# Scores behind the first half of PV, and FFN corrections further back among the V units

**Profile.** The page is one execution under the profiler, slowest core; times in us unless marked ns, Lnnn a source line. Parts: engine busy times, 40 slices in busy tenths (PEclk is TensorE's granted clock), DMA queues, the critical chain, the costliest instruction groups (busy, mean ns, idle before and its releaser), DMA issues.

```text
span 278.0 us, 4228 instructions; the slowest of 8 cores (276.2 to 278.3 us)
## 1 busy us (share of the span) xinstructions
PE 264.0 (95%) x1282; PEld 118.5 (43%) x1282; DVE 163.7 (59%) x284; ACT 150.1 (54%) x257; POOL 182.6 (66%) x134
## 2 busy tenths in 40 slices
PE   7769999999899999999999999999999999999991
PEld 2324444444343443444444444444444444444461
DVE  0003233037667788876967858778687686722454
ACT  3000001252434155787786877877878678774572
POOL 8997000015741307999999798797797977978551
PEclk9999999999999999999999999999999999999997
DMA  6999999999991333574596584675766864451145
GB/s 152 153 151 173 159 176 159 184 240 250 331 206 21 57 64 65 99 115 123 114 182 188 115 225 124 167 191 109 209 174 130 173 169 84 120 101 75 39 123 216
DMA packets 61269, 41.05 MB, mean 148 GB/s; under 512 B 52010, under 2 KB 52266, under 8 KB 61248
## 3 DMA queue, kind: packets, MB, share of 16 engines
q1 hardware_dynamic: 54640, 27.66, 42.8%
q0 software_dynamic: 6464, 13.00, 25.6%
q10 hardware_dynamic: 144, 0.13, 0.1%
HBM read 28.62 MB, written 8.39 MB: 133 GB/s over the span
## 4 chain that ended last, share of the span: by engine, by line
PE 81%; DVE 7%; DMA 5%; ACT 3%; issue 1%; POOL 1%; DVEq 0%; ACTq 0%; POOLq 0%
PE PB L414 37%; PE PB L427 19%; PE PB L256 13%; DMA WV<-wvP 5%; PE PB L377 5%; PE PB L246 3%; DVE PB L512 3%; PE PB L248 2%; DVE M L515 2%; ACT p L665 2%; PE PB L319 1%; POOL XT L773 1%; DVE ST L579 0%; DVE ring L576 0%; PE PB L388 0%
## 5 line engine op out<-in xcount | busy, mean ns | idle before, releaser
L414 PE MATMUL PB<-VH,pt 128*128 128x512 bf16 x512 | 113.3, 379 | 0.0
L414 PEld LDWEIGHTS PB<-VH,pt 128*128 128x128 bf16 x512 | 49.8, 98 | 60.6 <-issue 0.9
L256 PE MATMUL PB<-WV,XT 128*128 128x512 bf16 x256 | 57.1, 379 | 4.1 <-DMA WV<-wvP 2.5
L427 PE MATMUL PB<-WEFF,x1t 128*128 128x512 bf16 x240 | 53.9, 379 | 0.0
L665 ACT ACTIVATE p<-PB,NM 128x2048 bf16<-128x2048 f32 x16 | 31.5, 1969 | 23.2 <-DVE NM L519 23.2
L805 POOL TENSOR_TENSOR ring<-ring,BVB 128x1024 f32<-128x1024 f32 x16 | 37.6, 2351 | 4.3 <-DMA ring<-x 4.3
L512 DVE SCALAR_TENSOR_TENSOR PB<-KB,QC,PB 128x2048 f32<-128x2048 bf16 x16 | 37.6, 2349 | 4.6 <-PE PB L377 4.6
L817 POOL TENSOR_TENSOR ring<-ring,VT 128x1024 f32<-128x1024 f32 x16 | 37.7, 2354 | 3.3 <-POOL VT L813 3.3
L256 PEld LDWEIGHTS PB<-WV,XT 128*128 128x128 bf16 x256 | 24.4, 98 | 35.2 <-issue 6.9
L825 POOL TENSOR_TENSOR ring<-ring,BB 128x1024 f32<-128x1024 f32 x16 | 37.6, 2352 | 2.4
L822 POOL TENSOR_SCALAR ring<-ring,R,NM 128x1024 f32<-128x1024 f32 x16 | 19.1, 1196 | 30.1 <-ACT x1b L689 30.1
(11 more groups left out here) (83 smaller groups left out, 218.6 us busy)
## 6 DMA issues: line engine op xcount, KB each, us to landing
out<-ring SPq DMA_DIRECT2D x15, 512.0 KB, 2.8
ring<-x POOLq DMA_DIRECT2D x8, 512.0 KB, 52.5
ring<-x SPq DMA_DIRECT2D x8, 512.0 KB, 4.8
XT<-xP POOLq DMA_DIRECT2D x15, 256.0 KB, 27.2
WEFF<-WT POOLq DMA_DIRECT2D x8, 256.0 KB, 42.0
WV<-wvP POOLq DMA_DIRECT2D x7, 256.0 KB, 19.5
WQK<-wqkP POOLq DMA_DIRECT2D x2, 288.0 KB, 25.2
stg<-xP SPq DMA_DIRECT2D x1, 512.0 KB, 4.7
```

What stands on the lines that cost most here:

```text
L256: return te.matmul(bank(VBANK[u]), XT[:, o:o + 128], WV[:, (n * ND + c) * 512:(n * ND + c + 1) * 512], start=(c == 0), stop=(c == ND - 1))
L414: ins = te.matmul(bank(4 + n), PT[i % 4][:, c * 128:(c + 1) * 128], VH[:, c * D + n * 512:c * D + (n + 1) * 512], start=(c == 0), stop=(c ...
L427: ins = te.matmul(bank(6 + n), X1T[i % 4][:, c * 128:(c + 1) * 128], WEFF[:, c * D + n * 512:c * D + (n + 1) * 512], start=(c == 0), stop= ...
```

**Old kernel.**

| what | before |
|---|---|
| time, median of 3 runs | 281.12 us (280.16 to 281.86) |
| the profiled execution: its time, span of the slowest core | 280.4 us, 278.3 us |
| TensorE matmul busy (span of the page 278.0 us) | 264.0 us, 95% |
| GpSimd, VectorE, ScalarE busy | 182.6, 163.7, 150.1 us |
| chain that ended last, share of TensorE | 81% |
| smax: first pass L512, reduction L515, each | 2349 ns, 2292 ns |
| y_half L535, z_half L559, each | 751 ns, 692 ns |
| granted TensorE clock, 8 cores | 0.993 to 0.998 |

**Reference program.**

```python
q = einsum('bsd,pd->bsp', x, w_q) + b_q          # 129 columns
k = einsum('bsd,pd->bsp', x, w_k) + b_k
v = einsum('bsd,ed->bse', x, w_v) + b_v          # 1024 columns
k_full = concat([k_0, k]);  v_full = concat([v_0, v])
attn = softmax(q @ k_full.T)
x = layernorm(x + (x + attn @ v_full))
W_eff = W + up_aux @ (lora_up @ (lora_down @ down_aux))
x = layernorm(x + (x @ W_eff.T + b))
```

**Patch.** On TensorE each correction pair stands further back among the V units (the third behind unit 31), and in each cycle but that of tile 2 the scores of tile i+2 stand between the two halves of PV; in tile 2's cycle they stand behind both. VectorE's order follows, and the sums of tile i+2 (`row_sum`) go to the end of the cycle. PV of tile 0 waits for its banks and its last V chunk one by one.

```diff
                 if i >= 1:
                     te.wait_ge(v_y, 2 * (i - 1) + n + 1)
                 else:
-                    v_moved(29)
-                    v_moved(31)
+                    v_moved(29 + n)
                 for c in range(NT):
+                    if i == 0 and c == NT - 1:
+                        v_moved(30 + n)
                     ins = te.matmul(bank(4 + n), ...
@@ TensorE
             for u in range(18, 22):
                 vunit(u)
+            vunit(22)
             ct_pair(0)
-            vunit(22)
             vunit(23)
+            vunit(24)
             ct_pair(1)
-            vunit(24)
             vunit(25)
+            vunit(26)
             scores(1)
-            for u in range(26, 30):
+            for u in range(27, 32):
                 vunit(u)
             ct_pair(2)
-            vunit(30)
-            vunit(31)
             for i in range(NT):
-                if i + 2 < NT:
+                pv(i, 0)
+                if i + 2 < NT and i != 2:
                     scores(i + 2)
-                pv(i, 0)
                 if i < 2:
                     ct(6 + i)
                 pv(i, 1)
+                if i == 2:
+                    scores(i + 2)
                 if 2 <= i < NT - 2:
                     ffn(i - 2, 0)
                     ffn(i - 2, 1)
@@ VectorE
             for i in range(NT):
-                if i + 2 < NT:
+                y_half(i, 0)
+                if i + 2 < NT and i != 2:
                     smax(i + 2)
-                y_half(i, 0)
                 if i < 2:
                     weff(6 + i)
                 y_half(i, 1)
                 mean1(i)
-                if i + 2 < NT:
-                    row_sum(i + 2)
+                if i == 2:
+                    smax(i + 2)
                 if 2 <= i < NT - 2:
                     z_half(i - 2, 0)
                     z_half(i - 2, 1)
                     mean2(i - 2)
+                if i + 2 < NT:
+                    row_sum(i + 2)
```

**After the run.** Run time went up by 1.2%.

The changed kernel takes 284.39 us (median of 11 runs, 282.30 to 285.54), the kernel before 280.46 us in the same comparison: ratio 1.0122, 95% interval 1.0091 to 1.0152, so by the ratio 3.4 us slower (2.6 to 4.3); the two medians lie 3.9 us apart. The profiled execution took 282.3 us, the span of its slowest core is 279.9 us.

What follows compares the result with a forecast made beforehand. TensorE was taken to set the pace from the late V units on. Tile 5's scores and tile 3's first PV half, done near 127.5 instead of 125.4, gave +2.1 us: 283.2 us forecast, range 280.2 to 285.2.

Steps and rivals of the forecast that it cites:

- At most 1.8 us of waits can go: TensorE's waits for the exponential, 1.4 us ahead of the FFN corrections and 0.4 us ahead of scores, are all that can vanish.
- VectorE's order is what moves, and GpSimd's residual can hold up the exponential: On VectorE the residual half now precedes the maximum pass; tiles 0 to 2 are shorter than GpSimd's work on a tile.
- Scores of tile 5 start near 126.6: Tile 2's residual at 117.0, then halves and mean 1.9, tile 4's maximum pass 4.9, and 2.65 us to these scores.
- 0.3 in the residual: GpSimd takes 9.8 us from starting tile 0's normalised rows at 107.3 to finishing tile 2's residual at 117.0.
- 0.2 in the two halves and their mean: VectorE's work on tile 2 between its residual and the maximum pass of tile 4, put at 1.9 us.
- 0.3 from the maximum to the scores: The stretch from the maximum of tile 4 to the start of tile 5's scores, put at 2.65 us.
- The sum, scores of tile 5 after against before, is +2.1 us: Tile 5's scores end near 127.5; before, they and the first PV half of tile 3 were done by 125.4.
- The matmuls stay the same: TensorE's matmuls were taken as unchanged, adding no term to the sum; only VectorE's order was said to move.
- The later cycles neither lose nor recover it: Later cycles, bound by TensorE, were claimed to leave the +2.1 us from the early cycles as it is.
- With the residual of tile 2 over 3 us earlier it comes out at 279.3 us: The stated other outcome: GpSimd's residual lands over 3 us earlier than summed, and only the 1.8 us of waits go.

**Why the prediction was right.**

The main cause: the change let the maximum pass of tile 4 wait for GpSimd's residual of tile 2, which made TensorE stand idle 3.0 us ahead of the scores of tile 5, and behind that idle stretch TensorE's granted clock fell to 0.50 on five of eight cores. With GpSimd finishing that residual ahead of the bias of tile 0, and all else as changed, the kernel took 280.06 us, 0.9959 of the kernel before (0.9916 to 1.0002) where the change stood at 1.0122. The forecast had the first half of this cause and not the second, and its sum came as near as it did partly by luck: one part was 0.8 us too large, and another of 1.67 us was missing.

- *At most 1.8 us of waits can go.* Right. The waits of 0.94 and 0.45 us at the correction pairs vanished; those of the scores in the early tiles went from 0.25 + 0.19 to 0.39 us.
- *VectorE's order is what moves, and GpSimd's residual can hold up the exponential.* Right, and shown: VectorE waited 4.43 us for the residual of tile 2. Counted in the time of the core that the forecast was read from (its scores of tile 0 began 1.26 us later: 63.84 against 62.58), GpSimd began on tile 0 at 106.98 (forecast 107.3), and the residual of tile 2 was done at 116.73 (117.0).
- *Scores of tile 5 start near 126.6.* They started at 125.80 by the same count. The 0.8 us lie in three terms read a little too long, 0.3 in the residual, 0.2 in the two halves and their mean (117.25 - 115.58 = 1.67, forecast 1.9) and 0.3 from the maximum to the scores (122.19 to 124.54 = 2.35, forecast 2.65), and in the adding up: 117.0 + 1.9 + 4.9 + 2.65 is 126.45 and not 126.6. A gap of 0.11 us behind the residual goes the other way.
- *The sum, scores of tile 5 after against before, is +2.1 us.* On a core whose clock held, TensorE's work from the scores of tile 0 to the last FFN tile grew by 1.29 us. The sum was too large for such a core by those 0.8 us.
- *The matmuls stay the same.* This step failed: their number did, their time didn't. Behind the wait the granted clock fell to 0.50 on five of eight cores. On one of them the time from the scores of tile 0 to the last FFN tile was 207.82 us, on a core whose clock held 206.15, so 1.67 us more, and 16 matmuls of PV took 4.91 us instead of 3.62. The forecast was +2.1 us and the measurement +3.4 us; a core that was struck shows +1.29 + 1.67 = +2.96, so this is the term that the sum lacked. Where the other 0.4 us lie, no trace shows. With the wait filled by 13 extra matmuls the scores started no earlier, but the clock held, and the ratio to the kernel before came down to 1.0012.
- *The later cycles neither lose nor recover it.* Right to a hundredth: 144.17 us from the scores of tile 5 to the last FFN tile after, 144.18 us before for the same work.
- *With the residual of tile 2 over 3 us earlier it comes out at 279.3 us, 1.8 us under the kernel before.* With that residual finished ahead of the bias of tile 0, some 9 us earlier, the time from the scores of tile 0 to the last FFN tile fell by 1.06 us and not by 1.8: the scores still waited 0.39 and 0.64 us for exponentials.

Since the slowest of eight cores sets the time, a fall of the clock that strikes a core with some chance is paid nearly always. In the profiled execution the struck cores had a mean clock of 0.990 to 0.992 and the others 0.997 to 0.998. Of the core executions compared, 55 of 88 had a mean clock under 0.9925 with the change, at least three of the eight cores in each of the 11 runs; before it was 13 of 136 (where the clock fell there, no trace shows), with the residual early 6 of 80 and with the wait filled 2 of 80. The median span of the cores above that clock was 278.2, 276.9, 276.0 and 278.3 us in the same order: what the waits cost without the fall.

**What to carry to other kernels.**

When work is put behind another piece on a busy engine, follow what now stands ahead of it in the queues of the engines that feed it: here the reorder on TensorE was harmless, and the two residual halves of tile 2 moved ahead of the maximum pass of tile 4 on VectorE were not, in one early cycle alone. Price a new TensorE wait of 3 us at more than its length where the slowest of several cores sets the time (here 2.97 us, and 1.67 us behind it on the cores struck), and look at the mean clock of every core beside the spans. Two moves that look separate may need each other: with the correction pairs moved alone, the scores of tile 2 stood directly behind the third pair, waited 2.6 us for VectorE to take it out of the banks that they share, and the ratio was 1.0111.

**What the hardware showed.**

- An idle stretch of 2.97 us lowered TensorE's clock to 1.2 GHz on five cores, and one of the same length left three cores at 2.4 GHz, in one execution. Of the waits read, those of 0.4 to 0.9 us lowered it nowhere. A wait of 2.62 us, when only the pairs were moved, lowered it on four cores of eight, and the same wait with the new order from tile 3 on on six. The Trainium skill ("TensorE: Matmul & The Clock Gate", section "What's actually happening") says that the chip grants the clock by how busy the array has been and checks this on a schedule of its own, not tied to the kernel; the trace fits that, with five cores of eight struck by the same wait, but doesn't show why these five.
- A core can be struck twice: with the new order from tile 3 on, one core stood 2.98 us near 18 us, waiting for weights to arrive by DMA, and then 2.62 us ahead of the scores of tile 2. The granted clock fell to 0.50 behind both waits; the 104 matmuls behind the first took 24.29 us (22.62 on a core that had waited 0.97 us there, with the pairs moved alone), and its span was 283.6 us at a mean clock of 0.983. Where the second fall lies in the longest runs of the changed kernel, of which only spans and clocks are there, stays open.
- Being struck has no fixed price: in the same run one core lost 2.92 us behind the wait of 2.62 us (208.83 us from the scores of tile 0 to the last FFN tile, 205.91 on a core whose clock held), where the other five struck lost about 1.66 (207.57).
